# Two-layer graph attention: another route for tile 15, an earlier fold and value bias, and tile 31's low parts on VectorE

## The diff under test

Tile 15 takes the route of tile 31, with ScalarE issuing four of its twelve copies; `turn_last` and `order_adj` go. In the fold the high products come first, and the bias columns of the keys are split before the weights; the first queries no longer wait for the low part of the folded matrix at their start; 8 of the 14 filler calls stay. The split of the value bias moves ahead of `keep_q(0)` on ScalarE and VectorE. The low parts of tile 31 go from GpSimd to VectorE, between the row work of tiles 29 and 30, and GpSimd takes the inverse deviations of tiles 28 to 31 after all its low parts. VectorE splits x1's second group ahead of turning tile 15, and tile 31 is turned after the row work of tile 29.

```diff
-WARM = 8
+WARM = 6
 def by_dve(jj):
-    return (GROUPS - 1) * BLOCKS <= jj < ENTRIES and jj % 2 == 1
+    return (GROUPS - 1) * BLOCKS <= jj < ENTRIES and jj % 2 == 1 or jj >= LAYERS * ENTRIES - QUARTER
-def by_copies(n):
-    return n != TILES - 1
+def by_scratch(n):
+    return n % TILES != TILES - 1
...
+        def lent(i):
+            return BANDS - 1 if i < BANDS - 1 else BANDS - 2
...
             def spread_last(n):
...
-                        if b != i:
+                        if b != i and not (n == TILES - 1 and b == lent(i)):
...
             for n in range(ALL):
-                if n == ALL - 1:
+                if by_scratch(n):
+                    spread(n)
+                else:
                     spread_last(n)
-                elif by_copies(n):
-                    spread(n)
-                    sp.wait_ge(own_copied, COPIED[n] * BANDS)
-                else:
-                    sp.wait_ge(adj_ordered, n // TILES + 1)
+                    sp.wait_ge(last_banded, DMA * BANDS * (BANDS - 1) * (n // TILES + 1))
+                sp.wait_ge(own_copied, (n + 1) * BANDS)
                 if n + SLOTS < ALL:
                     load_adj(n + SLOTS)
...
         @block.gpsimd
...
             for n in range(TILES, ALL):
-                for q in range(QUARTER):
-                    keep_lo(ENTRIES + (n - TILES) * QUARTER + q)
-                if n > TILES:
+                if n < ALL - 1:
+                    for q in range(QUARTER):
+                        keep_lo(ENTRIES + (n - TILES) * QUARTER + q)
+                if TILES < n <= ALL - GROUP:
                     inverse_std(n - 1)
-            inverse_std(ALL - 1)
+            for n in range(ALL - GROUP, ALL):
+                inverse_std(n)
...
         @block.scalar
...
             def copy_own(n, parts=range(BANDS)):
...
+                    if n == TILES - 1:
+                        b = lent(i)
+                        act.dma_start(band(bands, i)[:, n % SLOTS, b], band(mix, b)[:, n % SLOTS, i * BANK:(i + 1) * BANK])\
+                            .then_inc(last_banded, DMA)
...
             nc.scalar.activation(wres_hl[:, 0], wres_raw, ACT.Copy).then_inc(wres_hi, 1)
+            split_bv()
             keep_q(0, second_pair)
             split_x(1)
             keep_row_const(0)
             split_wv(0)
-            split_bv()
...
             quarter(TILES - 1)
-            order_adj(TILES - 1)
             split_x1(0)
             softmax(TILES - 1)
-            quarter(TILES)
+            j0 = BLOCKS * (GROUPS - 1) - QUARTER
+            keep_hi(j0)
+            keep_hi(j0 + 1)
+            copy_own(TILES - 1, (0,))
+            keep_hi(j0 + 2)
+            copy_own(TILES - 1, (1,))
+            keep_hi(j0 + 3)
+            copy_own(TILES - 1, (2, 3))
             split_x1(1)
...
-            normalize(ALL - 4)
             quarters_of(ALL - 1)
             keep_low(ALL - 2)
-            normalize(ALL - 3)
-            normalize(ALL - 2)
+            for n in range(ALL - GROUP, ALL - 1):
+                normalize(n)
...
         @block.vector
...
+            split_bv()
             keep_q(0, second_pair)
             split_x(1)
             split_wv(0)
-            split_bv()
...
             keep_z(GROUPS - 2)
+            split_x1(1)
             turn_tile(TILES - 1)
             j0 = BLOCKS * (GROUPS - 1)
             keep_lo(j0 + 1)
             keep_lo(j0 + 3)
-            split_x1(1)
...
             turn_tile(ALL - 2)
-            for n in range(ALL - ROWS_LAG - 1, ALL):
-                if n == ALL - 3:
-                    turn_tile(ALL - 1)
-                keep_rows(n)
+            keep_rows(ALL - 4)
+            keep_rows(ALL - 3)
+            turn_tile(ALL - 1)
+            for jj in range(LAYERS * ENTRIES - QUARTER, LAYERS * ENTRIES):
+                keep_lo(jj)
+            keep_rows(ALL - 2)
+            keep_rows(ALL - 1)
...
         @block.tensor
...
             def turn_weights(layer):
-                pe.wait_ge(qk_loaded[layer], 2 * DMA)
                 for w in range(2):
+                    pe.wait_ge(qk_loaded[layer][w], DMA)
...
             def fold(layer):
-                pe.wait_ge(nat_lo, 3 * layer + 3)
-                for ic in range(CC):
-                    for i, (a, b) in enumerate(PARTS):
+                pe.wait_ge(nat_hi, 3 * layer + 3)
+                if layer:
+                    pe.wait_ge(nat_lo, 3 * layer + 3)
+                for i, (a, b) in enumerate(PARTS):
+                    if i:
+                        pe.wait_ge(nat_lo, 3 * layer + 1 + i)
+                    for ic in range(CC):
...
             def queries(gg, pair):
-                pe.wait_ge(m_lo, 2 * layer + 1)
                 if gg == 0:
+                    pe.wait_ge(m_hi, 1)
                     pe.wait_ge(x_lo, CC)
+                else:
+                    pe.wait_ge(m_lo, 2 * layer + 1)
...
-                    for i, (a, b) in enumerate(PARTS):
+                    for i, (a, b) in enumerate(PARTS if gg else (PARTS[0], PARTS[2], PARTS[1])):
+                        if gg == 0 and jc == 0 and a:
+                            pe.wait_ge(m_lo, 1)
...
             turn_weights(0)
-            warm(4)
+            warm(2)
             fold(0)
             fold_biases(0)
-            warm(2)
             queries(0, second_pair)
...
             for jj in range(j0 - QUARTER, j0):
                 mix_block(jj)
-            turn_last(TILES - 1)
             queries(GROUPS, first_pair)
```

More of the change, by code:

```diff
@@ L48 @@
 WIDE = D + 2
-WARM = 8
+WARM = 6
 PARTS = ((0, 0), (1, 0), (0, 1))
 def by_dve(jj):
-    return (GROUPS - 1) * BLOCKS <= jj < ENTRIES and jj % 2 == 1
+    return (GROUPS - 1) * BLOCKS <= jj < ENTRIES and jj % 2 == 1 or jj >= LAYERS * ENTRIES - QUARTER
 LO_BY_DVE = [sum(by_dve(k) for k in range(jj + 1)) for jj in range(LAYERS * ENTRIES)]
-def by_copies(n):
-    return n != TILES - 1
-COPIED = [sum(by_copies(k) for k in range(n + 1)) for n in range(ALL)]
-COPIED_OF_SLOT = [sum(by_copies(k) for k in range(n % SLOTS, n + 1, SLOTS)) for n in range(ALL)]
+def by_scratch(n):
+    return n % TILES != TILES - 1
+BOUNCED = [sum(by_scratch(k) for k in range(n + 1)) for n in range(ALL)]
+BOUNCED_OF_SLOT = [sum(by_scratch(k) for k in range(n % SLOTS, n + 1, SLOTS)) for n in range(ALL)]
 LO_BY_POOL = [jj + 1 - LO_BY_DVE[jj] for jj in range(LAYERS * ENTRIES)]
@@ L186, in two_layer_attention @@
         bres_loaded, bv_split, bv_made = sem("bres_loaded"), sem("bv_split"), sem("bv_made")
-        qk_loaded = [sem(f"qk_loaded{i}") for i in range(LAYERS)]
+        qk_loaded = [[sem(f"qk_loaded{i}{w}") for w in "qk"] for i in range(LAYERS)]
         wv_loaded = [sem(f"wv_loaded{i}") for i in range(LAYERS)]
@@ L190, in two_layer_attention @@
         x_first_loaded, x_rest_loaded = sem("x_first_loaded"), sem("x_rest_loaded")
-        adj_ordered = sem("adj_ordered")
         adj_loaded = [sem(f"adj_loaded{i}") for i in range(SLOTS)]
@@ L211, in two_layer_attention @@
         exped, inverted, combined = sem("exped"), sem("inverted"), sem("combined")
-        tile_turned, last_turned, mix_hi, mixed = sem("tile_turned"), sem("last_turned"), sem("mix_hi"), sem("mixed")
+        tile_turned, mix_hi, mixed = sem("tile_turned"), sem("mix_hi"), sem("mixed")
         pool_lo, dve_lo, rows_kept = sem("pool_lo"), sem("dve_lo"), sem("rows_kept")
@@ L240, in load_qk @@
                 sp.dma_start(qk_raw[:, layer, w], weights[layer][1 - w].rearrange(weight_view, p=P))\
-                    .then_inc(qk_loaded[layer], DMA)
+                    .then_inc(qk_loaded[layer][w], DMA)
             def load_x(at, loaded):
@@ L265, in spread @@
                 for i in range(CHUNKS):
-                    sp.wait_ge(bounced[i], len(others(i)) * DMA * COPIED[n])
+                    sp.wait_ge(bounced[i], len(others(i)) * DMA * BOUNCED[n])
                     for at in others(i):
@@ L392, in turn_to_nat @@
             def turn_to_nat(layer):
+                if layer:
+                    act.wait_ge(w_turned, 2 * layer + 1)
+                act.wait_ge(cols_loaded, DMA)
+                nc.scalar.activation(k_nat[:, 0, :, D:WIDE], b_col[:, layer].rearrange("p q c -> p c q"), ACT.Copy)\
+                    .then_inc(nat_hi, 1)
                 act.wait_ge(w_turned, 2 * layer + 1)
@@ L397, in turn_to_nat @@
                 nc.scalar.activation(k_nat[:, 0, :, 0:D], nat_ps(layer, 1), ACT.Copy).then_inc(nat_hi, 1)
-                act.wait_ge(cols_loaded, DMA)
-                nc.scalar.activation(k_nat[:, 0, :, D:WIDE], b_col[:, layer].rearrange("p q c -> p c q"), ACT.Copy)\
-                    .then_inc(nat_hi, 1)
             def keep_fold(layer):
@@ L485, in softmax @@
                     act.wait_ge(combined, n * CHUNKS)
[L486 to L489, removed]
+                nc.scalar.activation(probs_by_tile, scores, ACT.Exp, bias=exp_bias[:, n % 2:n % 2 + 1], scale=1.0,
                                      accum_out=row_sum[:, n % 2:n % 2 + 1]).then_inc(exped, 1)
```

(25 more changed lines are left out.)

## What the kernel has to compute

```python
def _layer(x, cooccur, wq, bq, wk, bk, wv, bv, scale):
    q = x @ wq.T + bq
    k = x @ wk.T + bk
    v = x @ wv.T + bv
    att = softmax(einsum('ac,bc->ab', q, k) * scale, axis=-1)
    att = att + cooccur
    return relu(att @ v)

def net(x, adj, ...):                       # x: 2048 x 256, adj: 2048 x 2048, float32
    h = _layer(x, adj, wq0, ..., scale) + (x @ wres.T + bres)
    h = _layer(h, adj, wq1, ..., scale) + h
    return layernorm(x + h)
```

## Where the time went without the edit

| what | before |
|---|---|
| time, median of 3 runs | 448.45 us (448.19 to 448.61) |
| the profiled execution | 449.77 us, span 447.9 us |
| granted TensorE clock, share of full speed | 0.995 |
| TensorE busy (PE) | 436.1 us, 97% of the span |
| VectorE busy (DVE) | 345.2 us, 77% |
| ScalarE busy (ACT) | 275.5 us, 62% |
| GpSimd busy (POOL) | 191.7 us, 43% |
| chain that ended last | PE 58%, DVE 17%, POOL 7%, ACT 7%, DMA 5% |

### Profiler output for the unedited kernel

One profiled execution on the slowest core, in us unless ns is written; L12 is line 12 of the kernel. 1 busy time (PEld: TensorE's weight loads), 2 busy tenths in 40 slices (PEclk: granted clock), 3 DMA queues, 4 the chain that ended last, 5 costly groups with the idle time before them and its releaser, 6 DMA issues.

```text
span 447.9 us, 6727 instructions
## 1 busy us (share of the span) xinstructions
PE 436.1 (97%) x2196; PEld 369.1 (82%) x2196; DVE 345.2 (77%) x622; ACT 275.5 (62%) x449; POOL 191.7 (43%) x203
## 2 busy tenths in 40 slices
PE   8899999999999999999999999999999999999985
PEld 8788887888888888887879888888888888888865
DVE  2766998787588678799944799788588868888962
ACT  4656557677355766693523667576577767777741
POOL 1200001354344444456883004555355515555875
PEclk9999999999999999999999999999999999999989
DMA  7938888888788788888031688888878886998521
GB/s 247 238 91 246 230 224 216 259 231 262 186 231 226 223 206 239 241 241 181 0 95 47 173 236 233 244 247 234 233 203 234 251 236 195 238 256 209 166 59 47
DMA packets 47042, 90.18 MB, mean 201 GB/s; under 512 B 9372, under 2 KB 19488, under 8 KB 42912
## 3 DMA queue, kind: packets, MB, share of 16 engines
q1 hardware_dynamic: 46288, 89.62, 73.4%
q10 hardware_dynamic: 656, 0.14, 0.1%
q0 software_dynamic: 64, 0.00, 0.0%
HBM read 63.25 MB, written 25.69 MB: 199 GB/s over the span
## 4 chain that ended last, share of the span: by engine, by line
PE 58%; DVE 17%; POOL 7%; ACT 7%; DMA 5%; issue 4%; SPq 1%; POOLq 0%; ACTq 0%; DVEq 0%
PE psum L1076 23%; PE psum L1096 11%; PE psum L1128 7%; PE psum L1131 5%; POOL ring L348 5%; PE psum L1053 4%; DVE turned L809 4%; DVE mix L777 4%; PE psum L1043 4%; DMA band_scratch<-mix 4%; DVE chunk_max L747 4%; ACT probs L489 2%; ACT bands L498 2%; DMA bands<-band_scratch 2%; SPq L268 1%
## 5 line engine op out<-in xcount | busy, mean ns | idle before, releaser
L348 POOL TENSOR_TENSOR ring<-turned,ring 128x512 fp32r<-128x512 f32 x120 | 158.1, 1349 | 223.0 <-ACT ring L480 223.0
L1076 PE MATMUL psum<-x_hl,q_hl 128*128 128x512 f32 x768 | 181.0, 391 | 0.5 <-ACT probs L489 0.3
L1076 PEld LDWEIGHTS psum<-x_hl,q_hl 128*128 128x128 f32 x768 | 142.6, 188 | 30.4 <-issue 1.6
L489 ACT ACTIVATE probs<-psum,exp_bias 128x2048 f32<-128x2048 f32 x32 | 63.2, 1975 | 87.2 <-DVE exp_bias L757 87.2
L1096 PE MATMUL psum<-ring,v_hl 128*128 128x512 f32 x384 | 90.3, 391 | 1.0 <-ACT ring L480 0.7
L777 DVE SCALAR_TENSOR_TENSOR mix<-probs,inv_sum,mix 128x512 f32<-128x512 f32 x124 | 87.0, 764 | 1.1
L747 DVE TENSOR_REDUCE chunk_max<-psum 128x1 f32<-128x512 f32 x128 | 80.4, 677 | 7.7 <-PE psum L1076 7.6
L1096 PEld LDWEIGHTS psum<-ring,v_hl 128*128 128x128 f32 x384 | 71.6, 188 | 17.6 <-POOL ring L348 1.9
L480 ACT ACTIVATE ring<-turned 128x512 fp32r<-128x512 f32 x128 | 72.0, 622 | 22.5 <-PE psum L1096 8.5
L498 ACT ACTIVATE bands<-mix 32x512 f32<-32x512 f32 x124 | 77.9, 629 | 10.5 <-DVE mix L777 7.8
L809 DVE STREAM_TRANSPOSE turned<-bands 128x512 f32<-128x512 f32 x124 | 77.0, 678 | 4.9 <-DMA bands<-mix 2.3
(11 more groups left out here) (87 smaller groups left out, 279.7 us busy)
## 6 DMA issues: line engine op xcount, KB each, us to landing
mix<-adj SPq DMA_DIRECT2D x128, 256.0 KB, 5.5
band_scratch<-mix SPq DMA_DIRECT2D x60, 192.0 KB, 4.2
bands<-band_scratch SPq DMA_DIRECT2D x60, 192.0 KB, 3.1
band_scratch<-mix SPq DMA_DIRECT2D x60, 128.0 KB, 3.8
bands<-band_scratch SPq DMA_DIRECT2D x60, 128.0 KB, 2.7
band_scratch<-mix SPq DMA_DIRECT2D x60, 64.0 KB, 3.8
bands<-band_scratch SPq DMA_DIRECT2D x60, 64.0 KB, 2.7
y<-x_columns SPq DMA_DIRECT2D x8, 256.0 KB, 3.3
```

Of the source, the lines that this page charges most:

```text
L348: pool.tensor_tensor(ring_block(jj, 1), turned_block(jj), ring_block(jj, 0).bitcast(F32), ALU.subtract).then_inc(pool_lo, 1)
L489: nc.scalar.activation(to, of, ACT.Exp, bias=exp_bias[:, n % 2:n % 2 + 1], scale=1.0, accum_out=row_sum[:, n % 2:n % 2 + 1]).then_inc(expe ...
L1076: ins = nc.tensor.matmul(psum[:, c, :], q_hl[:, gg % 2, a, jc, t * P:(t + 1) * P], x_hl[:, b, jc, c * BANK:(c + 1) * BANK], start=(i == 0 ...
```

## Forecast, written ahead of the run

The prediction took TensorE, busy for 97% of the span, to bound the kernel between its ends. It summed 2.6 + 0.3 + 4 = 6.9 us, took off 0.4 us, and forecast 442.0 us, between 440.0 and 444.7.

## On the chip

Change in run time: -1.3%.

The changed kernel takes 442.22 us (median of 6 runs, 441.53 to 443.87), the kernel before 448.53 us in the same comparison (6 runs, 447.07 to 449.19). The ratio is 0.9867, with a 95% interval from 0.9845 to 0.9889: about 6.3 us less.

What follows compares the result with a forecast made beforehand.

Steps and rivals of the forecast that it cites:

- the start: Up to the first values: queries 1.5 to 2 us earlier, no 1.28 us wait for the value bias; 2.6 us in all.
- the end: Tiles 30 and 31: GpSimd's work relieved, last store issued near 441 us rather than 445.3; 4 us gained.
- waits that move: Whole kernel: 0.4 us taken off the summed gain of 6.9 us.
- the middle: Between the layers at tile 15: 1.91 us of transposes leave TensorE, 1 to 2 us of waiting comes; 0.3 us gained.
- The premise: Between the kernel's ends: TensorE, busy for 97% of the span, waits almost only where changed, so savings there are kept.
- The step of the prediction that failed there: At the end: tile 31's four low parts on VectorE end near 435.2 us, replacing GpSimd's 5.23 us; last store near 441.
- one discount: At the start: VectorE's added work may hold up the queries' low parts, so 2.6 us is counted, not 3.3.
- tile 15's copies: Between the layers, the slower case: copies land some 8 us late, TensorE idle, about 450 us; chance of slower 0.03.

## Afterwards

### Why the prediction was right: the time, the start, and the end by another way

**The sum.** The forecast was 442.0 us, from 2.6 us at the start, 0.3 us between the layers and 4 us at the end, less 0.4 us for waits that move. The traces of before and after give 3.27 us ahead of tile 15, a loss of 0.55 us between the layers and a gain of 4.17 us at the end, 6.89 us in all. The medians differ by 6.3 us; the execution traced was 1.2 us above the median before and 0.6 us above it after. That the forecast lies within 0.3 us of the median is in part luck: the start was set too low and the middle too high by about as much. The premise that TensorE, busy nearly throughout, keeps what is saved held: the lead (how much earlier an instruction starts than in the kernel before) is 2.72 us at tile 16's exponentials and still 2.72 us at tile 31's.

**The main cause: GpSimd's order at the end, 4.17 us.** Before, GpSimd took tile 28's inverse deviation between the low parts of tiles 29 and 30. It had to wait there 1.51 us for VectorE, which turned a tile first, and TensorE waited 2.22 us for tile 30's low parts:

```profile
427.72 0.19 POOL L354 TENSOR_TENSOR var_eps<-mean_var,eps 128x1 f32<-128x1 f32 x1 [1.51 <-DVE mean_var L845]
```

The gain at the end is how much earlier the last row sum starts (VectorE's first operation on tile 31's finished rows), beyond the lead that the kernel already has at tile 31's exponentials. With GpSimd's old order alone put back into the changed kernel, TensorE's wait came back as 2.38 us and this gain fell from 4.17 us to nothing; the kernel took 446.63 us. So the whole of it needs the deviations behind all low parts. The later turn of tile 31 on VectorE and the later normalizations on ScalarE were in place in that run and gave nothing by themselves; whether the new order would do without them is not shown.

**The step of the prediction that failed there** is the path by which it reached its 4 us, and the price of the wait. It followed VectorE: tile 31 turned once its copies are there, its four low parts done near 435.2 us, then the row work, and the last store near 441 us rather than 445.3. It took GpSimd's 5.23 us for tile 31's low parts as a bound on TensorE's end, and gave the wait of 2.22 us no price of its own. With these low parts alone given back to GpSimd, the last row sum gained the same 4.19 us: they do not bind it. Nor does VectorE: in the changed kernel its low parts of tile 31 end at 432.02 us, and the last row sum, at 435.90 us, has waited 2.41 us for TensorE. The last store is issued at 438.38 us, which with the lead of 2.72 us is the 441 us predicted; since another path set it, this agreement is luck.

What the prediction left out is the clock. Before, after the idle 2.22 us TensorE ran at a granted clock of 0.50 for 2.70 us (of its two levels, 1.2 GHz rather than 2.4) and at a mean of 0.89 over the next 3.00 us. By these shares 2.70 x 0.50 + 3.00 x 0.11 = 1.7 us is lost, an estimate; with the wait that makes 3.9 of the 4.17 us. With GpSimd's old order put back the clock fell again, to 0.71 over 2.30 us and 0.62 over the next 2.70. The changed kernel stays at 1.00 and TensorE has no gap there. The Trainium skill says in "TensorE: Matmul & The Clock Gate", section "Part 1: The HAM clock gate", that a gate sets TensorE's clock to one of two rates by how busy it has been; the trace agrees with 0.50 after the idle stretch and 1.00 without it. Not every wait of this length costs the clock, though. With the split of the value bias late, TensorE stood idle for 2.13 us before the first values and ran at 1.00 right behind it (stretch, its us, busy time and count of PE, PEld, DVE, ACT and POOL, granted clock, DMA share, GB/s):

```profile
20.50:22.20 1.70, 1.68 (x14) 1.70 (x15) 1.08 (x2) 0.00 (x0) 0.00 (x0) 1.00 1.16 225
```

What sets the two places apart is not shown.

**What VectorE's low parts are worth** is another thing than predicted: nothing for TensorE, but 2.97 us for the stores. On GpSimd they pushed the deviations back, eight stores of tiles 28 to 30 then filled SP's queue for 4.01 us, and the final stores waited behind them; that kernel took 444.72 us. The two parts need each other. With the low parts on VectorE but GpSimd's old order there is no gain at the end. With the new order but the low parts on GpSimd the last stores are issued 1.2 us earlier than before (27.54 us after tile 31's exponentials, against 445.26 - 416.53 = 28.73), while both together make it 4.2 us (24.57). The store of before:

```profile
445.26 0.82 SPq L325 DMA_DIRECT2D out<-turned  x2
```

**The start was right in kind, and one discount was not needed.** The new fold brought the queries about 1.5 us forward (six kernels with it against two without; 1.40 us between the traces of before and after), at the lower edge of the 1.5 to 2 us predicted. The prediction took 0.7 us off because VectorE's work on the value bias might hold up the queries' low parts. It does hold the first of them up, by 0.59 us, but TensorE has other work meanwhile: from the queries to the scores it is 6.01 us with the bias early and with the bias late. The five kernels with the whole new start lead by 2.92 to 3.86 us at the first exponentials, about the 3.3 us that the prediction had before its discount. With the bias late alone, TensorE waited 2.13 us for it and the kernel took 445.17 us. Between the traces of before and after the early bias is worth 2.84 - 1.40 = 1.44 us.

**The middle is where the prediction had the wrong sign.** It set 1.91 us of saved transposes against 1 to 2 us of waiting and counted +0.3 us; the measure is -0.55 us, and with tile 15 given back to TensorE the stretch lost 0.02 us and the kernel took 441.16 us. The wait itself was as predicted (1.41 us ahead of tile 15's first block). The missing term is what comes behind it. The kernel before has there:

```profile
212.61 16.92 PE L1096 MATMUL psum<-ring,v_hl 128*128 128x512 f32 x72
229.37 4.24 PE L1076 MATMUL psum<-x_hl,q_hl 128*128 128x512 f32 x18
```

The lead over it is 212.61 - 209.17 = 3.44 us when that block starts and 229.37 - 226.65 = 2.72 us at the second layer's first scores. So another 0.72 us goes in these blocks (the mixing blocks of the first layer's last four tiles), where TensorE's matmuls stand idle 0.34 us for a low part of GpSimd and a weight load waits 0.55 us for another; the rest is not placed. That the blocks no longer have a stock of ready parts, since TensorE now starts as soon as the first one is there, is read from the order and was not tested by itself. The wait is VectorE's order, not tile 15's copies, which the prediction feared might land late: they had landed at 205.62 us, the turn began at 207.67. With the turn ahead of the split of x1 alone the idle time fell to 0.32 us, the stretch improved by 0.62 us and the kernel took 440.93 us.

### What to carry to other kernels

A short wait on TensorE has to be priced with the granted clock of the stretch behind it: here 2.2 us idle at the end cost about 4 us, while waits of 1.41 and 2.13 us elsewhere left the clock at 1.00, so the price is read from the trace and not from the wait's length. In an in-order queue, an off-path step that waits for another engine (one tile's deviation) delays everything behind it that is on the path; it belongs behind the last of that work, provided that nothing it releases then jams a queue at the end. And when parts of a change are to be told apart, the start of one and the same instruction in two traces, less the lead at the entry of the stretch, resolves steps of 0.1 us where medians with intervals of 0.4% do not.

### What the runs showed of the hardware that was not expected

A small operation of VectorE took three times as long in stretches in which GpSimd was at work. The scaling of the value bias (2x512) took 1.51 us both before the change and with the bias late, with GpSimd splitting x beside it, and 0.47 us in the changed kernel, with GpSimd idle:

```profile
11.91 0.47 DVE L715 TENSOR_SCALAR bv_hl<-q_hl,ident 2x512 fp32r<-2x512 f32 x1
```

In the same way the addition of the adjacency took 2.74 us for tile 14 and 5.86 us for tile 15, where GpSimd ran beside it:

```profile
186.41 2.74 DVE L777 SCALAR_TENSOR_TENSOR mix<-probs,inv_sum,mix 128x512 f32<-128x512 f32 x4
...
197.18 5.86 DVE L777 SCALAR_TENSOR_TENSOR mix<-probs,inv_sum,mix 128x512 f32<-128x512 f32 x4
```

So a part of what the early bias gains seems to come from running in a stretch without GpSimd. The Trainium skill says in "SBUF — State Buffer", section "Who interferes with whom", that VectorE and GpSimd share one pair of ports, and that of two operations which need it the one that comes second waits; these times agree with that, and no run here took GpSimd's work away by itself.
